# More unread TensorE matmuls, and one batch's moments and norm one step earlier, in a vision-transformer block

**Profiler page.** How to read it: one execution, slowest core, us unless ns; L and a number is a source line. 1 busy time by engine, 2 the same in 40 slices (tenths; PEclk the granted TensorE clock), 3 DMA queues, 4 the chain that set the end, 5 groups by cost and what they waited for, 6 DMA issues and landing times.

```text
span 610.4 us, 12654 instructions
## 1 busy us (share of the span) xinstructions
PE 563.4 (92%) x4496; PEld 463.4 (76%) x4497; DVE 301.3 (49%) x645; ACT 231.1 (38%) x386; POOL 255.2 (42%) x349
## 2 busy tenths in 40 slices
PE   2899989999999998798789999999999999999993
PEld 1776656676766665456679999999999999999993
DVE  6477576877878877747952222222222222222210
ACT  2542364666666666533232222222222222222210
POOL 3284463365655520114113444444444444444422
PEclk9999989999999999889799999999999999999997
DMA  8600000000001023439902222122222222222221
GB/s 213 215 1 2 4 2 3 2 21 19 20 23 33 22 88 93 144 114 384 392 26 35 34 43 34 34 34 34 35 40 36 34 40 37 35 34 34 34 24 20
DMA packets 27089, 37.79 MB, mean 62 GB/s; under 512 B 2712, under 2 KB 22960, under 8 KB 27056
## 3 DMA queue, kind: packets, MB, share of 16 engines
q1 hardware_dynamic: 17136, 24.14, 12.0%
q0 software_dynamic: 7680, 10.49, 10.7%
q10 hardware_dynamic: 2240, 2.70, 1.5%
HBM read 27.48 MB, written 9.58 MB: 61 GB/s over the span
## 4 chain that ended last, share of the span: by engine, by line
PE 80%; DVE 7%; DMA 5%; SPq 2%; issue 2%; ACTq 1%; ACT 1%; POOL 0%; POOLq 0%; DVEq 0%
PE m_ps L1417 25%; PE s_ps L1417 22%; PE o_ps L1417 17%; PE st_ps L1417 12%; DMA w_sb<-w 4%; DVE mx L1014 4%; PE o_ps L1796 1%; DMA xin<-x 1%; SPq L562 1%; ACTq L475 1%; DVE bst L960 1%; PE m_ps L1547 1%; PE m_ps L1538 1%; PE m_ps L1634 1%; SPq L564 0%
## 5 line engine op out<-in xcount | busy, mean ns | idle before, releaser
L702 POOL DMA_INDIRECT out<-yb,s_idx x34 | 65.8, 1935 | 86.1 <-DVE yb L1379 86.1
L1014 DVE TENSOR_REDUCE mx<-s_ps 128x4 f32<-128x1024 f32 x64 | 78.1, 1221 | 42.1 <-PE s_ps L1417 42.1
L795 ACT ACTIVATE pt<-st_ps 128x1024 f32<-128x1024 f32 x60 | 61.4, 1024 | 58.8 <-PE st_ps L1417 58.8
L1417 PE MATMUL s_ps<-kr,qm 32*128 32x256 f32 x512 | 73.4, 404 | 9.2 <-DVE mx L1014 9.1
L1417 PEld LDWEIGHTS s_ps<-xgt,w1c 128*128 128x128 f32 x640 | 74.5, 192 | 2.4 <-ACT xgt L922 1.4
L1417 PEld LDWEIGHTS st_ps<-xgt,w1c 128*128 128x128 f32 x640 | 74.5, 192 | 2.4 <-ACT xgt L922 1.4
L1417 PE MATMUL st_ps<-xgt,w1c 128*128 128x128 f32 x640 | 74.8, 275 | 1.2 <-ACT xgt L922 1.2
L1417 PE MATMUL s_ps<-xgt,w1c 128*128 128x128 f32 x640 | 74.8, 275 | 1.1 <-DVE w1c L1374 1.1
L1417 PE MATMUL m_ps<-w_sb,ht 128*128 x320 | 72.4, 379 | 0.0
L1417 PE MATMUL o_ps<-w_sb,ht 128*128 x320 | 72.4, 379 | 0.0
L1417 PE MATMUL st_ps<-qm,km 32*128 32x256 f32 x480 | 68.9, 404 | 0.0
(11 more groups left out here) (284 smaller groups left out, 827.2 us busy)
## 6 DMA issues: line engine op xcount, KB each, us to landing
w_sb<-w SPq DMA_DIRECT2D x16, 1024.0 KB, 8.6
out<-h SPq DMA_DIRECT2D x6, 256.0 KB, 2.3
xn_rows<-xn SPq DMA_DIRECT2D x6, 256.0 KB, 4.3
xin<-x SPq DMA_DIRECT2D x8, 128.0 KB, 4.8
xin<-x ACTq DMA_DIRECT2D x8, 128.0 KB, 6.0
wq_raw<-w_qkv SPq DMA_DIRECT2D x1, 768.0 KB, 7.2
xg<-xn_rows,g_idx POOLq DMA_INDIRECT x34, 2.8
out<-yb,s_idx POOLq DMA_INDIRECT x34, 4.1
```

The source lines that it names most:

```text
L702: pool.indirect_dma_start(out[:, :], bass.IndirectOffsetOnAxis(rows, 0), yb[:, par, :], None, compute_op=ALU.add).then_inc(y_added, 16)
L795: act.activation(pt[:, n % 4, :, :, :].rearrange("p r t q -> p (r t q)"), st_of(n)[:, :], ACT.Exp, scale=1.0 / HD ** 0.5).then_inc(exp_don ...
L1014: dve.tensor_reduce(out=mx[:, i % 2, :, col0:col0 + 2], in_=s_ps[:, :].rearrange("p (r t k) -> p t r k", r=2, t=2), op=ALU.max, axis=AX.X) ...
L1417: return pe.matmul(out_, lhs, rhs, start=start, stop=stop)
```

**Starting point.**

| | before |
|---|---|
| median of 3 runs | 612.55 us (609.74 to 614.82) |
| profiled execution | 612.18 us |
| its span | 610.4 us |
| mean granted TensorE clock | 0.981 of full speed |
| busy: TensorE, VectorE, ScalarE, GpSimd | 92%, 49%, 38%, 42% |

**Computes.**

```python
h = einsum('bnf,fd->bnd', patchify(x), W)                  # (8, 256, 320) x (320, 256)
h = (h - mean(h)) * rsqrt(var(h) + 1e-5) * gamma
h = concatenate([cls_tok, h], axis=1)                      # (8, 257, 256)

z = layernorm(h)
q, k, v = split(z @ w_qkv.T)                               # 16 heads of 16
q, k = rotary(q), rotary(k)
h = h + softmax(q @ k.T / sqrt(16)) @ v @ w_out.T + b_out

xn = layernorm(h) * f_gamma + f_beta
p = softmax(xn @ router_w.T / 1.5)                         # 8 experts
w, idx = top_k(p, 2)
out = h + sum_over_two(w * (silu(xn @ W1[e]) @ W2[e]))     # W1: 8 x 256 x 1024, W2: 8 x 1024 x 256
```

**Patch.** Batch 5's moments (VectorE, `stats_h1`) and its norm's scale and shift (GpSimd, `post`) move from step 63 to step 62. Unread matmuls are added at six places: by a new function `keep_next`, which writes into the bank of a use that is to come and so first asks `use_bank` for it, in steps 12, 64 and 65 (3, 2 and 3 of them); and by `keep_busy` in step 4 (3 instead of 2), in step 73 (one), after `rank_group(1)` (10 instead of 9) and before the second half of the list products (4).

```diff
-        plan("stats", 23, 72, 74)
-        plan("post", 23, 72, 74)
+        plan("stats", 23, 62, 72, 74)
+        plan("post", 23, 62, 72, 74)
...
+            def keep_next(n, *use):
+
+                m, _ = use_bank(*use)
+                for _ in range(n):
+                    mm(m[:, 0:NP_], eye[:, :], tab[:, 0:NP_], True, True)
+
...
                 if s == 4 and has(i):
                     turn_max(i, 0)
+                if k == 12:
+                    keep_next(3, "v", 2)
+                if k == 64:
+                    keep_next(2, "xnt", B - 3)
+                if k == 65:
+                    keep_next(3, "xnt", B - 3)
+                if k == 73:
+                    keep_busy(3, 1)
                 if k == AT_RANK:
                     rank_group(0)
...
                 if 3 <= k <= 5:
-                    keep_busy(2, (1, 2, 2)[k - 3])
+                    keep_busy(2, (1, 3, 2)[k - 3])
...
             keep_busy(3, 7)
             rank_group(1)
-            keep_busy(3, 9)
+            keep_busy(3, 10)
...
+                if c == 17:
+                    keep_busy(3, 4)
                 last = mm(bank[2][:, 0:2 * SLOTS], ohp[:, c, :], vals[:, c, 0:2, :].rearrange("p v s -> p (v s)"),
                           c == iv_order[0], c == iv_order[-1])
```

**Outcome.** Run time went up by 1.1%.

The changed kernel takes 618.59 us (median of 16 runs, 617.69 to 625.03) against 614.22 us for the kernel before (16 runs, 609.74 to 620.84): a ratio of 1.0108, 95% interval 1.008 to 1.0137. The ratio leaves disturbed runs out and so is not quite that of the medians. The kernel is slower by 1.1%. The profiled execution took 620.0 us with a span of 618.2 us, against 612.18 and 610.4.

The account below looks back on a forecast made before the run. Engines in lockstep to step 71, then the expert weights' 23.34 us transfer, were taken to bound the kernel. Terms -1.2 + 4.5 - 2 = +1.3 us gave 613.8 us, 8 times in 10 between 608.5 and 618.5.

Parts of the forecast that it names:

- The wait at the bank: Step 64: new matmuls need the bank of the class token's product, so TensorE stops until about 256.7 us.
- The earlier moments: Steps 64 to 66: batch 5's moments a step sooner remove the exponential's wait for GpSimd, worth about 2 us.
- The delay of step 66: After the stop, two matmuls, step 65's scores and three matmuls: step 66 starts near 260 instead of 255.44, 4.5 us late.
- The 2 us regained behind it: Behind step 66's late start, scores and weighing at full clock regain about 1.5 to 2 us; the sum took 2.
- Routing ends some 8 us ahead of that transfer: Before the experts: routing ends some 8 us before the 23.34 us weight transfer; unread matmuls behind step 72 change nothing.
- Step 12: Three unread matmuls of 0.47 us fit its pause and hold the clock; up to 1.7 us back, 1.2 counted.
- The strongest way to the other side: Steps 64 to 70: TensorE hardly loses at the bank, the clock holds through steps 66 to 70; 609 us.

**Why the prediction was right about the wait and wrong about the size.**

The main cause of the loss is the wait that the unread matmuls of step 64 bring with them, and the half clock behind it. These matmuls ask for a PSUM bank that VectorE reads only at the end of its step 65; TensorE works in program order, so it stood there for 4.27 us with useful work queued behind, and did the next 6.9 us at half clock. With these two matmuls and the three of step 65 taken out, the changed kernel went from a ratio of 1.0108 to 0.999 against the kernel before. Added alone to the kernel before, the five gave 1.0191. The same five in the other bank, with a wait of 0.47 us, gave 0.998, and the wait without any matmul 1.0064. Without the five, TensorE waits for that bank as well, but 1.01 us and behind step 66's scores.

**The wait at the bank was right.** The prediction found from the order of bank uses that the bank of batch 5's transposes is that of the class token's product. It put the end of the wait 7.2 us after step 63's maximum (256.7 in the old trace); it came after 253.77 - 246.69 = 7.08 us.

**The earlier moments were right.** Batch 5's moments and norm, done one step sooner, were put at about 2 us. Without the five matmuls step 66 came 3.94 us after the maximum, against 5.92 in the kernel before: 1.98 us.

**The delay of step 66 was mis-sized, by the clock.** The prediction said that the clock may fall in the longer pause, but its sum priced the two matmuls, the scores and the three matmuls at full clock: 0.47 us a matmul and 1.1 us for the scores, 3.4 us in all, and so 4.5 us late. They took 260.64 - 253.77 = 6.87 us, twice that, and the delay was 8.03 us. The stretches from 255 to 265 us show a granted clock of 0.50 with TensorE busy all the time: that is 1.2 GHz, the lower of the two levels, against 2.4 GHz at 1.00. The page "TensorE: Matmul & The Clock Gate" of the Trainium skill, section "What's actually happening", names these two states of the clock and says that the lower one is the default, which activity releases. On the two levels the trace agrees: 1.0 us for an unread matmul here, 0.47 at full clock.

**The 2 us regained behind it did not come in the profiled execution.** The prediction had the clock back at full behind step 66. From step 66's scores to the first weight request the changed kernel took 19.1 us against 18.4 before, +0.7 in place of -2. The clock was still 0.84 and 0.76 from 265 to 275 us. With the four list matmuls taken out, where these steps are the same, the clock was 1.00 there and the stretch took 275.9 - 260.32 = 15.6 us, 2.9 less than before. So this term differs from one execution to the next, and the sum should have carried it as a range, not as a gain.

**The step that failed outright was "Routing ends some 8 us ahead of that transfer, so the unread matmuls behind step 72 cost and bring nothing".** Its 8 us fit the moment at which the expert numbers are ready, 298.7 us in the kernel before, where the weights arrived at 283.87 + 23.34 = 307.2 us. But the first expert's transposes stand in TensorE's program behind the second list product, one of those that list the tokens of each expert's slots, and it waits for more of VectorE's routing work. In the kernel before that product ran from 306.41 to 307.48 us, and the first expert's matmul then waited only 1.07 us for VectorE's copy of the weights: the slack was about 1 us. And the four matmuls do not lie in the pause of 2.34 us before the list's second half: the waits for VectorE's and ScalarE's values stand ahead of them in the loop, so they start when the pause is over and hold the list up by 3.2 us. With them the first expert's matmul comes 37.7 to 40.0 us after the first weight request, without them 35.5 to 36.0: 1.7 us lost in the changed kernel's profile. Taking them out as well as the five turned 0.999 into 0.9916.

**Step 12 was put at 1.2 us, and no run shows that its matmuls brought anything.** The prediction let three unread matmuls fill a pause of step 12, behind which the clock had fallen to 0.66. They do lie in that pause, with their bank free; the clock stayed at 1.00, and the changed kernel was 0.87 us faster between the maxima of steps 0 and 63 (202.53 us against 203.40). But the kernel before with only the five matmuls of steps 64 and 65, which has nothing new in step 12, kept 1.00 there too in its profile and took 202.53 us as well. That the number came near is luck.

**The strongest way to the other side** was that TensorE would hardly lose at the bank. Nothing of it came: the wait was 4.27 us in the changed kernel, 4.25 alone, 5.44 without the earlier moments.

The sum was +1.3 us. With the sizes of the profiles it is -0.87 (steps 0 to 63) + 8.03 (step 66) + 0.72 (behind it) + 1.72 (routing) = +9.60 us; input loads that ended 1.96 us later in the profiled execution of the kernel before, and 0.16 us at the end, make the 7.8 us between the spans. Of the 8.3 us that the sum missed, 3.5 are the delay of step 66, 2.7 the gain behind it, 1.7 routing and 0.3 step 12. The ratio of the timed runs, 1.0108, is 6.6 us.

**What to carry to other kernels.**

An unread matmul fills a pause only if it can start when the pause starts: look at every wait that stands ahead of it in its engine's program, the one that its output bank brings included, and find in the trace when the last of them ends. If it ends later than the pause, the filler makes the pause longer, and all that follows in order pays, here at the lower clock. Slack is read at the last instruction that the next stage stands behind in program order, not at the first result that it needs.

**What was not expected of the hardware.**

Full use did not bring the clock back at once. In the changed kernel TensorE had a pause of 4.27 us and was then busy 5.00 of 5 us from 255 to 260 and from 260 to 265 us, and the granted clock was 0.50 in both; in the kernel without the four list matmuls, after the same pause, it was 0.50 and then 0.89. With the five matmuls in the other bank the clock even fell under full use: TensorE was busy 5.00 of 5 us in each of the three stretches from 250 to 265 us, and the clock was 1.00, 0.90 and 0.76. These runs do not show what sets the difference.

A wait for VectorE's read of a PSUM bank cost the clock here. With 4.25 us of it alone the clock was 0.69, 0.63 and 0.71 in the three stretches of 5 us from 250 us; with neither the wait nor the matmuls it was 1.00, 0.76 and 0.89. The Trainium skill, page "TensorE: Matmul & The Clock Gate", section "Loop structure matters more than you think", says of VectorE's copy out of PSUM that it "doesn't break PE warmth", in a loop whose next matmuls follow immediately. Here they could not follow until the read was done, so the trace does not speak against the page: the wait cost the clock, not the read.
